# Ids for the one-hot compares: from a broadcast DMA in SBUF to a spread by TensorE in PSUM

## The edit

The ids of the ten tables are loaded once as a 10x512 array by one small DMA. DVE rounds them into a matmul operand and builds a selector `pick` from the identity, and PE spreads the ids of one table over 128 partitions with one matmul into a PSUM bank for DVE and one into a bank for ACT, two tables ahead. DVE compares with `tensor_tensor`, two to five chunks in one instruction, reading the ids from PSUM. ACT makes one chunk of an 8-chunk table (before: two) and two of a 10-chunk table. The ring of one-hot buffers has 10 places instead of 8, and DVE makes the first three chunks of a table ahead of its `split_lo`.

```diff
-OH_RING, IDS_RING = 8, 4
-WARM_UP = 9
+OH_RING, IDS_RING = 10, 2
+FOR_ACT, FOR_DVE = 0, 1
+IDS_AHEAD = 2
+WARM_UP = 7
...
-ACT_CHUNK = [(i, c) for i in range(NOH) for c in (3, 7)]
+ACT_CHUNK = [(i, c) for i in range(NOH) for c in ((7,) if CHUNKS[i] == 8 else (5, 9))]
...
-                sp.dma_start(ids[:, i % IDS_RING, :], ids_bcast[ONE_HOT[i]:ONE_HOT[i] + 1, :].to_broadcast([P, B])
-                             ).then_inc(ids_in[i % IDS_RING], 16)
...
+        def ids_bank(i, eng):
+            return gram[:, eng, i % IDS_RING * 4:i % IDS_RING * 4 + 4, :].rearrange("p q c -> p (q c)")
...
+            def spread_ids(i):
+                if i >= NOH:
+                    return
+                if i >= IDS_RING:
+                    pe.wait_ge(onehot_dve, chunks_made(DVE_CHUNK, i - IDS_RING))
+                    pe.wait_ge(onehot_act, chunks_made(ACT_CHUNK, i - IDS_RING))
+                for eng in (FOR_DVE, FOR_ACT):
+                    pe.matmul(ids_bank(i, eng), pick[:, i, :], ids_rounded[:, :], start=True, stop=True
+                              ).then_inc(ids_full, 1)
...
             for i in range(NOH):
                 one_hot_product(i)
+                spread_ids(i + IDS_AHEAD)
...
-                act.activation(distance[0:KP, n % 2, :], ids[0:KP, i % IDS_RING, :], ACT.Abs,
+                act.activation(distance[0:KP, n % 2, :], ids_bank(i, FOR_ACT)[0:KP, :], ACT.Abs,
...
             for i in range(NOH):
                 if i + 1 < NOH:
                     split_hi(i + 1)
-                if i:
-                    one_hots(i, 7)
-                one_hots(i + 1, 3)
+                one_hots(i)
...
-            def one_hot(i, c):
-                n = CHUNK0[i] + c
-                wait_onehot_free(dve, n - OH_RING)
-                dve.tensor_scalar(onehot[0:KP, n % OH_RING, :], ids[0:KP, i % IDS_RING, :],
-                                  row0[CHUNKS[i]][0:KP, c:c + 1], None, ALU.is_equal).then_inc(onehot_dve, 1)
+            def one_hot(i, a, b):
+                n, slot = b - a, (CHUNK0[i] + a) % OH_RING
+                wait_onehot_free(dve, CHUNK0[i] + b - 1 - OH_RING)
+                dve.tensor_tensor(
+                    onehot[0:KP, slot:slot + n, :],
+                    ids_bank(i, FOR_DVE)[0:KP, :].rearrange("p (o b) -> p o b", o=1).to_broadcast([KP, n, B]),
+                    row0[CHUNKS[i]][0:KP, a:b].rearrange("p (c o) -> p c o", o=1).to_broadcast([KP, n, B]),
+                    ALU.is_equal).then_inc(onehot_dve, n)
...
             for i in range(NOH):
                 if i + 1 < NOH:
+                    dve.wait_ge(ids_full, 2 * i + 3)
+                    one_hots(i + 1, 0, 3)
                     split_lo(i + 1)
-                    dve.wait_ge(ids_in[(i + 1) % IDS_RING], 16 * ((i + 1) // IDS_RING + 1))
-                    one_hots(i + 1, [c for a, c in DVE_CHUNK if a == i + 1])
+                    if CHUNKS[i + 1] == 8:
+                        one_hots(i + 1, 3, 7)
+                    else:
+                        one_hots(i + 1, 3, 5)
+                        one_hots(i + 1, 6, 9)
```

More of the change, by code:

```diff
@@ L160, with build @@
 ROWS_OUT = 3 * 32 + NF
-def build(nc, dense, ids_rows, ids_bcast, tables, w1, w2, b2, w3, out):
+def build(nc, dense, ids_rows, ids_hot, tables, w1, w2, b2, w3, out):
     with ExitStack() as ctx:
@@ L171, in build @@
         idx = sb("idx", [P, TILES, NTAB], I32)
-        ids = sb("ids", [P, IDS_RING, B], I32)
+        warm = sb("warm", [P, 1])
         row0 = {c: sb(f"row_of_partition_{c}", [P, c]) for c in sorted(set(CHUNKS))}
@@ L190, in build @@
         w1_lo = sb("w1_lo", [P, K1, H1], F32R)
+        ids_in_sb = dots[0:NOH, 0:B // HQ, :].rearrange("i a b -> i (a b)").bitcast(I32)
+        pick = w1_hi[0:NOH, 0:3, :].rearrange("k a b -> k (a b)")[:, 0:NOH * P].rearrange("k (i p) -> k i p", p=P)
+        ids_rounded = w1_hi[0:NOH, 3, :]
         w2_raw = sb("w2_raw", [P, N1, H2])
@@ L208, in build @@
         idx_in = sem("idx_in")
-        ids_in = [sem(f"ids_in{k}") for k in range(IDS_RING)]
+        ids_in = sem("ids_in")
+        pick_ready = sem("pick_ready")
+        ids_rounded_ready = sem("ids_rounded_ready")
+        ids_full = sem("ids_full")
         table0_in = [sem(f"table0_in{k}") for k in range(2)]
@@ L307, in _ @@
                     sp.dma_start(table[lo:hi, 0, a:c, :], rows[lo:hi, a:c, :]).then_inc(table0_in[k], 16)
-            load_ids(1)
             load_table(1)
             sp.dma_start(x_rows[:, :, :], dense.rearrange("(t p) d -> p t d", p=P)).then_inc(x_in, 16)
-            load_ids(2)
-            load_ids(3)
             for i in range(2, NOH):
                 load_table(i)
-                if i + 2 < NOH:
-                    load_ids(i + 2)
                 if i == NOH - 1:
@@ L519, in _ @@
                 pe.matmul(gram[:, 0, 0, :], ident[:, :], ident[:, :], start=True, stop=True)
+            pe.wait_ge(pick_ready, 1)
+            pe.wait_ge(ids_rounded_ready, 1)
+            for i in range(IDS_AHEAD):
+                spread_ids(i)
             for i in range(NOH):
                 one_hot_product(i)
+                spread_ids(i + IDS_AHEAD)
                 if i >= FIRST_TABLE:
@@ L617, in _ @@
             act.dma_start(idx[:, :, :], ids_rows).then_inc(idx_in, 16)
-            act.dma_start(ids[:, 0, :], ids_bcast[ONE_HOT[0]:ONE_HOT[0] + 1, :].to_broadcast([P, B])
-                          ).then_inc(ids_in[0], 16)
+            act.dma_start(ids_in_sb[:, :], ids_hot).then_inc(ids_in, 16)
             act.wait_ge(row0_ready, len(row0))
+            copy(warm[:, :], row0[CHUNKS[0]][:, 0:1])
             split_hi(0)
@@ L626, in groups, with one_hots @@
                         group_copy(act, copy, *k, look_act)
[L628 to L631, removed]
+            def one_hots(i):
+                act.wait_ge(ids_full, 2 * i + 2)
+                for c in [c for a, c in ACT_CHUNK if a == i]:
                     one_hot(i, c)
-            one_hots(0, 3)
-            one_hots(0, 7)
             for i in range(NOH):
@@ L727, in split_lo @@
                                       ).then_inc(lo_ready, 1)
-            def one_hot(i, c):
-                n = CHUNK0[i] + c
-                wait_onehot_free(dve, n - OH_RING)
-                dve.tensor_scalar(onehot[0:KP, n % OH_RING, :], ids[0:KP, i % IDS_RING, :],
-                                  row0[CHUNKS[i]][0:KP, c:c + 1], None, ALU.is_equal).then_inc(onehot_dve, 1)
+            def one_hot(i, a, b):
[6 more added lines that the diff above has]
+                    ALU.is_equal).then_inc(onehot_dve, n)
             dve.memset(eT[:, :, NF:SLOTS], 0.0).then_inc(pads_ready, 1)
+            dve.wait_ge(ident_ready, 2)
+            copy(pick[:, :, :], ident[0:NOH, 0:NOH].rearrange("k (i o) -> k i o", o=1).to_broadcast([NOH, NOH, P])).then_inc(pick_ready, 1)
+            dve.wait_ge(ids_in, 16)
+            copy(ids_rounded[:, :], ids_in_sb[:, :]).then_inc(ids_rounded_ready, 1)
             dve.wait_ge(row0_ready, len(row0))
@@ L741, in groups, with one_hots @@
                         group_copy(dve, copy, *k, look_dve)
[L743 to L749, removed]
+            def one_hots(i, a, b):
+                wrap = min(b, a + OH_RING - (CHUNK0[i] + a) % OH_RING)
+                one_hot(i, a, wrap)
+                if wrap < b:
+                    one_hot(i, wrap, b)
+            dve.wait_ge(ids_full, 1)
+            one_hots(0, 0, 2)
             split_lo(0)
-            one_hots(0, mine[2:])
+            one_hots(0, 2, 7)
             for i in range(NOH):
                 if i + 1 < NOH:
+                    dve.wait_ge(ids_full, 2 * i + 3)
+                    one_hots(i + 1, 0, 3)
                     split_lo(i + 1)
-                    dve.wait_ge(ids_in[(i + 1) % IDS_RING], 16 * ((i + 1) // IDS_RING + 1))
-                    one_hots(i + 1, [c for a, c in DVE_CHUNK if a == i + 1])
+                    if CHUNKS[i + 1] == 8:
[3 more added lines that the diff above has]
+                        one_hots(i + 1, 6, 9)
                 if i == 1:
@@ L850 @@
         "ids_rows": np.ascontiguousarray(ids.reshape(TILES, P, NTAB).transpose(1, 0, 2)),
-        "ids_bcast": np.ascontiguousarray(ids.T),
+        "ids_hot": np.ascontiguousarray(ids.T[ONE_HOT]),
         "w1": np.ascontiguousarray(w1_rows.reshape(K1 + 1, P, H1).transpose(1, 0, 2)),
@@ L863 @@
     out = nc.dram_tensor("out_y", (1, B), F32, kind="ExternalOutput").ap()
-    build(nc, ap["dense"], ap["ids_rows"], ap["ids_bcast"], [ap[f"tbl_{f}"] for f in range(NTAB)],
+    build(nc, ap["dense"], ap["ids_rows"], ap["ids_hot"], [ap[f"tbl_{f}"] for f in range(NTAB)],
           ap["w1"], ap["w2"], ap["b2"], ap["w3"], out)
```

## The computation

```python
e = jnp.stack([tbl_0[ids[:, 0]], ..., tbl_25[ids[:, 25]]], axis=1)      # 512 x 26 x 128
combined = jnp.concatenate([dense[:, None, :], e], axis=1)              # 512 x 27 x 128
inter = jnp.einsum('bfd,bgd->bfg', combined, combined)[:, iu, ju]       # upper triangle
h = jnp.concatenate([dense, inter, dense], axis=1)                      # 512 x 607
h = jnp.maximum(h @ W_top1 + b_top1, 0.0)                               # 512
h = jnp.maximum(h @ W_top2 + b_top2, 0.0)                               # 256
y = h @ W_top3                                                          # 1
```

## Baseline

| | |
|---|---|
| median of 3 runs | 137.73 us (137.03 to 137.76) |
| profiled execution, its own time | 136.45 us |
| its span | 134.7 us |
| PE busy | 116.0 us, 742 matmuls |
| DVE busy | 73.7 us |
| ACT busy | 77.0 us |
| POOL busy | 75.8 us |
| DMA moved | 14.60 MB |

### Its profile

How to read it: one execution, slowest core, us unless ns; L and a number is a source line. 1 busy time by engine, 2 the same in 40 slices (tenths; PEclk the granted TensorE clock), 3 DMA queues, 4 the chain that set the end, 5 groups by cost and what they waited for, 6 DMA issues and landing times.

```text
span 134.7 us, 2026 instructions
## 1 busy us (share of the span) xinstructions
PE 116.0 (86%) x742; PEld 100.2 (74%) x742; DVE 73.7 (55%) x142; ACT 77.0 (57%) x130; POOL 75.8 (56%) x73
## 2 busy tenths in 40 slices
PE   4789933999989969999769998979996999976993
PEld 4657723787867748878759997779995979875990
DVE  5375585679598589994393236550553032444221
ACT  0578199669999899993833544551425222355131
POOL 2678878788878887898797877887720000000000
PEclk9999996589999999999999999977999999999999
DMA  3999977385859999702111221122110000000000
GB/s 114 175 258 317 266 182 212 107 253 83 234 162 239 258 267 364 256 6 57 41 26 50 63 51 46 39 58 63 39 39 0 0 5 0 0 0 5 0 0 1
DMA packets 6441, 14.60 MB, mean 108 GB/s; under 512 B 1984, under 2 KB 2496, under 8 KB 6304
## 3 DMA queue, kind: packets, MB, share of 16 engines
q1 hardware_dynamic: 4096, 9.97, 27.2%
q0 software_dynamic: 2048, 4.20, 12.1%
q10 hardware_dynamic: 288, 0.32, 1.0%
HBM read 14.47 MB, written 0.00 MB: 107 GB/s over the span
## 4 chain that ended last, share of the span: by engine, by line
PE 58%; ACT 15%; DMA 14%; DVE 6%; issue 3%; SPq 1%; ACTq 0%
PE gram L419 18%; DMA table<-in_tbl 14%; PE late L389 8%; PE late L390 8%; ACT eT L590 4%; PE gram L435 4%; ACT table_hi L590 4%; PE late L453 4%; PE late L454 3%; PE late L455 3%; PE look L399 3%; ACT distance L606 2%; ACT onehot L610 2%; PE look L491 2%; DVE w_lo L806 2%
## 5 line engine op out<-in xcount | busy, mean ns | idle before, releaser
L344 POOL DMA_INDIRECT e_rows<-in_tbl,idx x64 | 74.9, 1170 | 21.8 <-issue 19.2
L389 PE MATMUL late<-onehot,table_hi 125*128 125x512 f32 x86 | 37.6, 438 | 7.9 <-ACT eT L590 4.5
L390 PE MATMUL late<-onehot,table_lo 125*128 125x512 f32 x86 | 35.8, 417 | 0.0
L732 DVE TENSOR_SCALAR onehot<-ids,row_of_partition 125x512 fp32r<-125x512 int32 x66 | 27.9, 485 | 4.5 <-PE late L390 2.1
L419 PE MATMUL gram<-eT 128*123 128x104 f32 x256 | 28.7, 270 | 1.9 <-DVE dots L567 1.2
L419 PEld LDWEIGHTS gram<-eT 128*123 128x123 f32 x256 | 28.1, 188 | 2.3 <-ACT dots L590 1.4
L389 PEld LDWEIGHTS late<-onehot,table_hi 125*128 125x128 f32 x86 | 17.6, 205 | 14.7 <-ACT eT L590 5.8
L590 ACT ACTIVATE dots<-gram 32x208 f32<-32x208 f32 x32 | 10.7, 334 | 19.5 <-PE gram L419 19.3
L567 DVE COPY dots<-gram 32x208 f32<-32x208 f32 (+1 forms) x32 | 12.0, 376 | 17.3 <-PE gram L419 17.0
L390 PEld LDWEIGHTS late<-onehot,table_lo 125*128 125x128 f32 x86 | 17.7, 206 | 3.4
L725 DVE TENSOR_TENSOR table_lo<-table,table_hi 125x1024 fp32r<-125x1024 f32 (+2 forms) x11 | 13.2, 1198 | 9.7 <-ACT table_hi L590 9.7
(11 more groups left out here) (49 smaller groups left out, 111.2 us busy)
## 6 DMA issues: line engine op xcount, KB each, us to landing
table<-in_tbl SPq DMA_DIRECT2D x6, 448.0 KB
ids<-in_ids_bcast SPq DMA_DIRECT2D x9, 256.0 KB, 4.8
table<-in_tbl SPq DMA_DIRECT2D x3, 560.0 KB
w_raw<-in_w SPq DMA_DIRECT2D x1, 1280.0 KB, 7.6
e_rows<-in_tbl,idx POOLq DMA_INDIRECT x64, 3.5
w_raw<-in_w SPq DMA_DIRECT2D x1, 512.0 KB, 8.6
table<-in_tbl SPq DMA_DIRECT2D x2, 224.0 KB
table<-in_tbl SPq DMA_DIRECT2D x6, 52.0 KB
```

The costliest lines, as they stand in the source:

```text
L344: pool.indirect_dma_start(out=e_rows[:, t % 2, s, :], out_offset=None, in_=tables[f][:, :], in_offset=bass.IndirectOffsetOnAxis(ap=idx[:, ...
L389: pe.matmul(bank, table_hi[0:KP, i % 2, c, :], hot, start=c == 0, stop=False)
L390: last = pe.matmul(bank, table_lo[0:KP, i % 2, c, :], hot, start=False, stop=c == CHUNKS[i] - 1)
L732: dve.tensor_scalar(onehot[0:KP, n % OH_RING, :], ids[0:KP, i % IDS_RING, :], row0[CHUNKS[i]][0:KP, c:c + 1], None, ALU.is_equal).then_inc ...
```

## Expected

DVE was taken to bound the table stage: about 44 + 13.5 = 57.5 us of work, less 1.5 us, begun near 6.3 us, then 1.9 us of PE, ending near 65.5 instead of 64.0 us; kernel 139.2 us, range 135.5 to 142.5.

## Timing with the edit

Change in run time: +1.1%.

The changed kernel takes 138.08 us (median of 42 runs, 135.99 to 140.53), beside 137.49 us for the kernel before in the same series (42 runs). Taken over the executions of each kernel within 1.5% of its fastest one alone, the ratio, after to before, is 1.0113 with a 95% interval of 1.0078 to 1.0148: the change makes the kernel slower by about 1.1%. The medians of all 42 differ by less, 0.6 us or 0.4%; what the clock may have to do with that is taken up behind the experiments. The profiled execution took 137.81 us, its span is 136.1 us.

The account below looks back on a forecast made before the run.

Parts of the forecast that it names:

- DVE becomes the limit: Table stage: DVE's compares grow from 66 chunks in 27.9 us to 73 in 41.4 us, using nearly all its idle time.
- The last compare between 62.5 and 64 us, the stage's end near 65.5: Table stage: DVE's last compare ends there, PE has four chunks, 1.9 us, behind it; the stage ended at 64.0 us before.
- 57.5 us: DVE's work in the table stage: about 44 us plus 13.5 us more for compares, begun near 6.3 us.
- overlaps: Table stage: 1.5 us taken off DVE's about 57.5 us of work to place the last compare.
- The kernel's step of 1.5 us: Table stage ends near 65.5 us instead of 64.0, everything later left alone; kernel likeliest 139.2 us.
- Neither side decides: Table stage: neither earlier loads and seven fewer ACT chunks nor PE's 20 short matmuls decide, because DVE becomes the limit.
- The way to the other side: Table stage: DVE never waits, PE loses its slow stretch, stage ends at 61.5 us, kernel 135.2 us; chance of faster 0.25.

## Review

### Why the prediction was right, and where it was off

**The main cause.** The change took the one-hot compare out of a fast form and gave DVE more of it, and DVE became the engine that sets the end of the table stage. Its compares grew from 27.9 us (66 chunks by `tensor_scalar` from SBUF, 0.42 us each) to 42.3 us (73 chunks by `tensor_tensor` with the ids in PSUM, 0.54 us for each further chunk of an instruction). Of these 14.4 us, 11.4 are the form, as the same 73 chunks took 30.9 us by `tensor_scalar` from SBUF, and 3.0 the seven chunks more. DVE is busy 57.0 us of the stage's 59.5, and the stage ends 1.35 us later, 65.35 instead of 64.0 us; everything behind it is as long as before (70.75 and 70.7 us). Two runs show that it is DVE: with seven chunks given back to ACT the stage ended at 63.65 us and the kernel took 134.66 us, and with DVE's compares back in the SBUF form it ended at 63.08 us and the kernel took 136.72 us, not told apart from the kernel before. With PE relieved instead, by 16 of its 20 spreading products, it ended at 65.56 us, and PE's waits for DVE from 16 us on rose from 1.7 to 5.1 us.

**DVE becomes the limit: right.** The forecast was that its compares grow by so much that it never gets free. Their price was taken from two rows of the kernel before, a `tensor_tensor` of 1024 columns and one that reads 512 columns from PSUM. They gave 41.4 us, and 42.3 us were measured. The Trainium skill states it in "VectorE: DVE Perf Modes", section "Why PSUM operands drop a tier": an fp32 operation with an operand in PSUM goes at one element a cycle. The trace agrees, 536 ns for each further 512 columns. Its fit for an fp32 `tensor_tensor` add, (N + 151) / 0.96 ns for N columns in that page's section "The TRN2 errata", gives 691 ns for 512 columns and 533 ns for each further 512. The trace agrees there too: the compares of one chunk took 689 ns. But a `tensor_tensor` with both inputs in SBUF is no faster: `table_lo` took 1218 ns for 1024 columns and the compare 1220 ns. So the runs show what the new form costs as a whole; that the PSUM operand by itself costs anything they do not show, as `tensor_scalar` from PSUM was not run.

**The last compare between 62.5 and 64 us, the stage's end near 65.5: right**, at 63.13 and 65.35 us. DVE's work was forecast as 57.5 us and measured as 57.0; of its 12.3 us of waits between the first compare and the last (the prediction read roughly 11) 1.4 us were left. The 1.5 us taken off that sum as overlaps came from no row; what fills its place is that 1.2 us of the counted work comes behind the last compare, so that term fits by luck. The forecast also took ACT for the fullest engine of the old stage, where PE was busier (50.4 against 47.5 us), but nothing in the sum rests on it.

**The kernel's step of 1.5 us** agrees with the ratio (1.0113, some 1.5 us) and with the two profiles (1.4 us), but the medians of all executions differ by only 0.6 us. So the time itself, 139.2 us, was 1.1 us too high against the median of 138.08 us: 0.2 us because it was built on three runs with a median of 137.73 us, the rest because the step is smaller there. That the step came out so near is in part luck, as the last paragraph of this section shows.

**"Neither side decides": half right.** The forecast was that neither the relief (less ACT work, fewer loads) nor the 20 spreading products that PE gets would set the end. The relief did come, with PE's waits for ACT down from 6.2 to 0.2 us, and DVE's load took its place. But the 20 products put PE at 55.5 of 59.5 us, within 2 us of DVE (51.6 us with 16 of them left out). With PE that close, relief of DVE by 3.7 us moved the stage by only 1.7, and relief by 11.4 us by only 2.3; from 16 us on PE then waited 0.7 us for DVE in the one case and not at all in the other.

**The way to the other side: mis-sized.** It said that DVE would not wait, PE would lose its slow stretch of 20 to 28 us, and the stage would end at 61.5 us. Both conditions came true: once begun, DVE waited only 1.4 us, and after 14.7 us no table product ran at the slow pace (0.43 us from one to the next instead of 0.23). Still the stage ended at 65.35 us: 55.8 us of DVE work up to the last compare, begun at 5.9 us, and the 2.2 us of PE behind it give 63.9 us even without a wait, which leaves no room for 61.5. The forecast had the 57.5 us of work in its own sum and should have struck this case out.

**Where the hoped-for gain went.** The table load of 7.0 us in the old chain is gone from the new one. A part of the gain is in the clock. At a mean granted clock of 1.00, the kernel before has a span of 131.2 us (one execution, in another series) and the changed one 134.3 us (three), so at equal clock the change costs about 3 us. The rest of the kernel takes 69.2 us at that clock (two other kernels' profiles), so the old stage without its slow stretch at 20 to 28 us (granted clock 0.57) would end near 62 us, an estimate, and not at 64.0. The changed kernel's stage ran without such a stretch and still ended at 65.35 us. That the medians differ by only 0.6 us fits this: the mean granted clock was above 0.97 in 26 of the 44 executions of the changed kernel and in 7 of the 27 of the old kernel that have it on record. That the low clock lies inside the stage is shown for the one profile of the old kernel only (0.94 there, against 1.00). How much the removed loads alone are worth stays open: with nine of ten left out of the old kernel its stage ended at 60.76 us, 3.2 us earlier, but 2.4 us of that may be the slow pace of 12 products.

### What to carry to other kernels

Before a compare is moved to another form or to read PSUM, price it per column in both forms: merging chunks saved starts of 0.15 us (689 - 536 ns) here, but a merged chunk cost 0.54 us without its start, and a chunk in the old form 0.42 us with it. Where an engine's new work, added up, fills the stage, the waits that the change removes elsewhere can't come out as time; and the engine next in line (here PE, then the gathers) caps what relief of the first one can return. A split between two engines has to be set again whenever the price of a piece changes: one chunk more on ACT was worth 1.7 us of the stage.

### What the runs showed of the hardware

The gathers on POOL go at the pace that DVE's compare leaves them. Their mean was 1170 ns before, and 1137, 1139, 1141 and 1166 ns in the four other kernels whose DVE compares with `tensor_scalar` from SBUF. It was 1055, 1029 and 1058 ns in the three whose DVE compares with `tensor_tensor` from PSUM. The row of the kernel with the SBUF compares, which has the changed kernel's loads but for one broadcast, and the row of the changed kernel:

```profile
L342 POOL DMA_INDIRECT e_rows<-in_tbl,idx x64 | 72.8, 1137 | 21.8 <-issue 18.9 <-DMA idx<-in_ids_rows 2.6 <-PE look L446 0.3
```

```profile
L340 POOL DMA_INDIRECT e_rows<-in_tbl,idx x64 | 67.5, 1055 | 21.8 <-issue 19.2 <-DMA idx<-in_ids_rows 2.6
```

The loads differ little, so it is the compare (its form and the place of its ids, which no run parts), and the last gather of the changed kernel ended 7.4 us earlier than before (91.0 instead of 98.4 us). The Trainium skill states a lock in "SBUF — State Buffer", section "Who interferes with whom": `tensor_scalar` in a two-port mode keeps GpSimd off a shared pair of SBUF ports. The trace agrees in direction; the slowing is about 80 ns a gather.

The granted clock in the profile reads 1.00 in the first 10 us of the changed kernel, while its table products there start 0.43 us apart, the slow pace; they reach 0.23 us at 14.7 us. At the start the spacing of the products is the better reading.
